# Graph network on one core: order of the first loads, and size of the pieces in which the aggregation tables are zeroed

**Profile.** The page is one execution under the profiler, slowest core; times in us unless marked ns, Lnnn a source line. Parts: engine busy times, 40 slices in busy tenths (PEclk is TensorE's granted clock), DMA queues, the critical chain, the costliest instruction groups (busy, mean ns, idle before and its releaser), DMA issues. The chain is left out here.

```text
span 5044.2 us, 85240 instructions
## 1 busy us (share of the span) xinstructions
PE 3587.7 (71%) x14952; PEld 2267.7 (45%) x14955; DVE 3320.4 (66%) x9089; ACT 1762.1 (35%) x5462; POOL 2869.7 (57%) x2337
## 2 busy tenths in 40 slices
PE   0578677676899999962683896777777767139992
PEld 0344322222576666652572564444444335126662
DVE  4665576667788888864345565777787777215555
ACT  1344344344222222231001462666566665101110
POOL 1666588688788888813331236777777771442220
PEclk9999888778899999986556997776677786569996
DMA  9577677677677777773233443444444441322225
GB/s 294 99 129 124 108 120 118 94 118 110 109 117 117 113 115 110 111 226 81 86 92 125 119 119 87 119 117 118 117 121 118 118 118 27 121 96 63 63 63 171
DMA packets 441770, 578.98 MB, mean 115 GB/s; under 512 B 63973, under 2 KB 382908, under 8 KB 439221
## 3 DMA queue, kind: packets, MB, share of 16 engines
q0 software_dynamic: 185920, 285.92, 32.5%
q1 hardware_dynamic: 247038, 259.00, 18.5%
q10 hardware_dynamic: 8716, 33.03, 1.6%
HBM read 317.74 MB, written 260.83 MB: 115 GB/s over the span
## 5 line engine op out<-in xcount | busy, mean ns | idle before, releaser
L330 POOL DMA_INDIRECT agg<-rows,idx x880 | 1525.9, 1734 | 460.2 <-ACT rows L308 204.2
L2664 POOL DMA_INDIRECT ring<-projected,ix x832 | 814.0, 978 | 253.6 <-issue 230.7
L2954 PE MATMUL pa<-weighted,one_hot 128*128 128x264 f32 x1760 | 744.4, 549 | 292.5 <-DVE weighted L2796 282.2
L343 PE MATMUL pr<-XN,mt 128*128 x1760 | 661.6, 464 | 21.0 <-ACT rows L308 0.5
L2954 PEld LDWEIGHTS pa<-weighted,one_hot 128*128 128x128 f32 x1760 | 383.7, 253 | 553.2 <-issue 263.1
L1815 POOL DMA_INDIRECT expert_out<-yo,row_i x190 | 182.9, 962 | 553.3 <-DVE row_i L1864 498.2
L314 ACT ACTIVATE mt<-pm 128x128 f32<-128x128 f32 x880 | 241.8, 275 | 720.1 <-PE pm L352 710.0
L308 ACT ACTIVATE rows<-pr 128x260 f32<-128x260 f32 x880 | 340.6, 387 | 364.4 <-PE pr L343 251.2
L2805 DVE TENSOR_TENSOR XN<-pa,XN 128x264 f32 x880 | 376.4, 428 | 88.2 <-PE pa L2954 62.0
L2796 DVE TENSOR_TENSOR weighted<-ring,step_weight 128x264 f32<-128x264 f32 x880 | 366.2, 421 | 78.8 <-issue 75.5
L2884 ACT ACTIVATE one_hot<-distance,ones 128x128 f32<-128x128 f32 x880 | 353.4, 402 | 157.7 <-PE pa L2954 135.2
(11 more groups left out here) (388 smaller groups left out, 6120.8 us busy)
## 6 DMA issues: line engine op xcount, KB each, us to landing
src_rows<-srows SPq DMA_DIRECT2D x110, 512.0 KB
agg<-WS ACTq DMA_DIRECT2D x16, 1625.0 KB, 27.4
agg_in<-agg SPq DMA_DIRECT2D x40, 650.0 KB, 7.4
xi<-expert_in SPq DMA_DIRECT2D x190, 128.5 KB, 2.2
y_in<-expert_out SPq DMA_DIRECT2D x30, 640.0 KB, 7.0
expert_in<-zrow SPq DMA_DIRECT2D x25, 642.5 KB, 5.8
agg<-rows,idx POOLq DMA_INDIRECT x880
ring<-projected,ix POOLq DMA_INDIRECT x832
```

Of the source, the lines that this page charges most:

```text
L330: pool.indirect_dma_start(out=self.g.agg[a][:, :], out_offset=bass.IndirectOffsetOnAxis(ap=self.IDX[:, h, j:j + 1], axis=0), in_=self.R[:, ...
L343: pe.matmul(self.pr[:, j % 2, 0:GW], self.MT[:, j % 4, :], cut(self.g.XN, at * GW, [1, GW]), start=True, stop=True).then_inc(self.s_r, 1)
L2664: pool.indirect_dma_start(out=cut(RG, (b * U + j) * XW, [1, XW]), out_offset=None, in_=flat(g.xp, 0, [XW, NP], [1, XW]), in_offset=bass.In ...
L2954: pe.matmul(pa[:, j % 4, 0:AW], OH[:, j % 4, :], PR[:, j % 4, :], start=True, stop=True).then_inc(s_pa, 1)
```

**Starting point.**

- measured, median of 3: 5053.85 us (5049.46 to 5063.78)
- profiled execution: 5046.38 us, its span 5044.2 us
- busy: PE, DVE, POOL, ACT: 71%, 66%, 57%, 35%
- DMA share and GB/s, 0 to 30.3 us: 0.82, 257
- DMA share and GB/s, 58 to 73.5 us: 1.00, 421
- DMA share and GB/s, 73.5 to 98 us: 1.01, 395
- zeroing DMAs: 16 of 1625 KB, median 27.4 us from issue to landing

**Reference program.**

```python
edge_index = jnp.stack([src, dst])      # 106250 edges, sorted by dst
xn = _layernorm(x, axis=-1)             # x is 6250 x 256, float32
x = x + _L0_gnn_ref(xn, ..., edge_index) + _L0_mix_ref(xn[None], ...)[0]
x = x + _L0_ffn_ref(_layernorm(x)[None], ...)[0]
xn = _layernorm(x, axis=-1)
x = x + _L1_gnn_ref(xn, edge_index, ...) + _L1_mix_ref(xn[None], ...)[0]
x = x + _L1_ffn_ref(_layernorm(x)[None], ...)[0]
# in _L0_gnn_ref:
dst = edge_index[0]
nbr = edge_index[1]
agg = jax.ops.segment_sum(x[nbr], dst, num_segments=n)
```

**Patch.** The last targets are read first of all, from the input, into the first row of `g.srci`, whose last two entries are set by a memset. X is no longer loaded in the first stage but at the start of the second, from ACT's queue ahead of the zeros, and VectorE waits for it before `bn_stats`. The zeros are written from 650 columns of WS (2,600 bytes in a partition) read five times, in place of 3,250 columns (13,000 bytes) read once; the number of DMAs and their bytes stay.

```diff
@@ setup_phase, sync
-                for t in range(0, FULL, 12):
-                    sp.dma_start(g.X[:, t:t + 12, :],
-                                 x[t * P:(t + 12) * P, :].rearrange("(t p) d -> p t d", p=P)).then_inc(s_in, 16)
-                sp.wait_ge(s_x0, 1)
-                sp.dma_start(g.X[0:REST, FULL, :], x[FULL * P:N, :]).then_inc(s_in, 16)
+                sp.dma_start(g.srci[0:1, 0:E // P], dst[0:E // P * P].rearrange("(o t p) -> o t p", o=1, p=P)[:, :, P - 1],
+                             allow_slow_non_contiguous=True).then_inc(s_edge, 16)
...
-                sp.wait_ge(s_in, 16 * (FULL // 12 + 1))
-                sp.wait_ge(s_edge, 64)
+                sp.wait_ge(s_edge, 80)
@@ setup_phase, gpsimd and vector
+                pool.memset(g.srci[0:1, E // P:ET], PAD_NODE)
...
-                dve.memset(cut(g.WS, 0, [1, ZC]), 0.0).then_inc(s_z, 1)
+                dve.memset(cut(g.WS, 0, [1, ZC // ZPIECES]), 0.0).then_inc(s_z, 1)
@@ constants
-ZPARTS = 4
+ZPARTS, ZPIECES = 4, 5
@@ steps_phase
-        lrow = sb("last_dst", [1, ET], I32)
+        lrow = g.srci[0:1, 0:ET]
@@ sync
-                sp.dma_start(lrow[:, :], flat(g.edst, P - 1, [ET, 1], [P, ET]),
-                             allow_slow_non_contiguous=True).then_inc(s_in, 16)
@@ scalar
+                for t in range(0, FULL, 12):
+                    act.dma_start(g.X[:, t:t + 12, :],
+                                  x[t * P:(t + 12) * P, :].rearrange("(t p) d -> p t d", p=P)).then_inc(s_in, 16)
+                act.dma_start(g.X[0:REST, FULL, :], x[FULL * P:N, :]).then_inc(s_in, 16)
+                zw = ZC // ZPIECES
                 for a in range(AGGS):
                     for z in range(ZPARTS):
-                        act.dma_start(flat(g.agg[a], z * ZC, [ZPARTS * ZC, P], [1, ZC]), cut(g.WS, 0, [1, ZC])).then_inc(g.s_agg, 16)
+                        act.dma_start(flat(g.agg[a], z * ZC, [ZPARTS * ZC, P], [zw, ZPIECES], [1, zw]),
+                                      cut(g.WS, 0, [0, ZPIECES], [1, zw])).then_inc(g.s_agg, 16)
@@ vector
-                dve.wait_ge(s_in, 16)
                 dve.tensor_scalar(out=wrow[:, :], in0=lrow[:, :], scalar1=7, scalar2=None,
                                   op0=ALU.logical_shift_right).then_inc(s_row, 1)
...
+                dve.wait_ge(s_in, 16 * (FULL // 12 + 1))
                 for t in range(T):
                     last = dve.bn_stats(out=ST[:, t, :], in_=g.X[:, t, :])
```

More of the change, by code:

```diff
@@ L84, in _, with setup_phase @@
                     pool.sem_clear(s)
[L87 to L91, removed]
+def setup_phase(nc, g, src, dst):
+    names = ["s_iota", "s_pad", "s_f", "s_z", "s_blk", "s_const"]
+    with phase(nc, names, ["s_edge"]) as (held, sems):
+        s_iota, s_pad, s_f, s_z, s_blk, s_const, s_edge = sems
         blk_i = held.enter_context(nc.sbuf_tensor(own(nc, "blk_i"), [P, P], I32))
@@ L128, in _ @@
             def _(dve):
-                dve.memset(g.X[:, FULL:T, :], 0.0).then_inc(s_x0, 1)
-                dve.memset(cut(g.WS, 0, [1, ZC]), 0.0).then_inc(s_z, 1)
+                dve.memset(g.X[:, FULL:T, :], 0.0)
+                dve.memset(cut(g.WS, 0, [1, ZC // ZPIECES]), 0.0).then_inc(s_z, 1)
                 dve.memset(cut(g.XN, D, [GW, T], [1, 1]), 1.0)
@@ L737 @@
 PAIRS = len(SHIFTS)
-ZPARTS = 4
+ZPARTS, ZPIECES = 4, 5
 ZC = -(-NP * GW // P // ZPARTS)
-assert ZC * ZPARTS * P == NP * GW and GW <= ZC <= 2 * (PAIRS + 1) * P
+assert ZC * ZPARTS * P == NP * GW and ZC % ZPIECES == 0 and GW <= ZC // ZPIECES <= 2 * (PAIRS + 1) * P
 TURNED = [0, 1, 2, 3, 4, 8, 12, 16]
@@ L1108, with steps_phase @@
 SCOLS = SROWS // P
-def steps_phase(nc, g):
+def steps_phase(nc, g, x):
     names = ["s_iota", "s_row", "s_bc", "s_sb", "s_k", "s_tk", "s_gf", "s_tp", "s_out", "s_fin", "s_pk", "s_rf", "s_ne", "s_pen",
@@ L3078, in gnn_kernel @@
             g.vs = sb0("vs", [P, 2])
-            setup_phase(nc, g, x, src, dst)
-            steps_phase(nc, g)
+            setup_phase(nc, g, src, dst)
+            steps_phase(nc, g, x)
             graph = Graph0(nc, g, mix0)
```

**Predicted.** It took the 16 DMA engines, writing zeros at 410 GB/s, as the limit over the first 131 us. A 45 us gain shrank to ends near 100 or 112, weighed to about 24 us: 5030 us, range 5008 to 5045.

**After the run.** New time over old: 1.0017, so close to no change.

The changed kernel takes 5069.52 us (median of 20 runs, 5056.63 to 5077.74) against 5058.36 us (5049.46 to 5072.0) before: ratio 1.0017, 95% interval 1.0009 to 1.0025, so 11 us slower by the medians. The forecast was 5030 us, 24 us faster than the 5053.85 us that it started from.

A forecast was written before the change was run, and what follows sets the result against it.

The forecast's parts named there:

- the early part: First stage ends near 11 us in place of 30; chain from last targets to gathered edges starts near 12, ends near 52.
- 27.7 us wait for the last targets: VectorE released only at 58.07: 832 pieces of 4 bytes, 52 per engine, about 0.5 us apiece, one zero piece ahead of each.
- X landing 16 us after its issue: X, 6.4 MB, now loaded in the second stage, lands about 16 us after its issue, in time for the statistics.
- the hold of ACT: If ACT's issue of five times as many zero pieces waits for room, its square root comes late: end near 112, gain 19 us.
- the end without a hold, near 100: Zeros need about 64 us at 410 GB/s, from about 27 us on, and share engines with small writes: end near 100, not 85.
- The way to the slower side: Smaller zero pieces run well below 410 GB/s and hold ACT: stage ends near 133 us, kernel about 5057 us; chance slower 0.05.
- the 45 us of the chain: Gathered edges near 52 us, then 32.6 us as before to the stage's end near 85: gain of 45 us, not expected whole.
- what the stage gained: Later stages wait only for the end of this one, so the stage's gain should reach the kernel's end.

**Why the prediction was wrong.**

**The main cause.** Zeroing the tables in pieces of 2,600 bytes keeps ACT in the issue of the zeros until 124.83 us (98.89 us of issue, 27.11 before), and the square root and the 17 us of normalizing stand behind that. The next stage starts at 142.84 us in place of 130.75. With the new order of loads kept and the zeros in whole pieces of 13,000 bytes, it started at 120.49 and the kernel took 0.9986 of the time before (0.9977 to 0.9995); with the small pieces it takes 1.0017 (1.0009 to 1.0025). With ACT's work given to VectorE and the small pieces kept, the next stage started at 123.66: 15 of these 19 us are the work that stood behind the issue, 4 an issue that was over sooner. (That kernel as a whole took 1.0069 of the time before, 1.0054 to 1.0083, for a loss in a later loop whose cause is open.)

**Right: the early part.** The forecast read the 27.7 us wait for the last targets as one zero piece passed ahead of each 4-byte piece. The queues passed 585 and 585 packets in 16 us of that stretch. It put the end of the first stage near 11 us and the gathered edges near 52; the stage ended at 11.0, and no packet of the gathers came later than 50 us. VectorE turned to the edges only at 57.95, because of X: the forecast had X landing 16 us after its issue, but VectorE had it only 30.6 us after (11.02 to 41.60), and 16.4 us of statistics on X come first.

**Wrong: the hold of ACT.** The step that failed is "its square root comes late, and the last 17 us ... hang on it: end near 112, a gain of 19 us". The mechanism was named, and its size was off by 31 us: the square root was put near 95, about when 64 us of zeros at 410 GB/s would be over, and it came at 126.16. Three things made the hold longer; the sizes of the last two are estimates.
- The 4-byte writes of the step tables ran beside the zeros. From 77 to 110 us the two queues passed 2399 and 2401 packets, and the DMA engines moved 188 GB/s. With the three tables written in 28-byte rows, that stretch moved 382 GB/s, ACT's issue ended at 101.6, and the next stage started at 119.62; the kernel took 0.9999 of the time before (0.9988 to 1.0011). This is the largest part of the error, 23 us.
- Small pieces go slower even almost alone: 374 GB/s, against 420 GB/s in whole pieces. At 26.6 MB that is 8 us, by 26.6/0.374 less 26.6/0.420.
- From 30 to 41 us, while the end of X, the first zeros and an earlier table of 896 4-byte entries were on their way, the engines moved only 114 GB/s. Against 410 GB/s that is 8 us. Whether the 4-byte entries are the cause there was not tried.

Together this is more than 31 us, because ACT was not held to the very end: the last zeros were written at about 139 us, 14 us after its issue was over.

**Wrong: the end without a hold, near 100.** The forecast gave the small writes after the gathers some 15 us more for sharing the engines with the zeros. They had taken 26 us alone; among the zeros of the changed kernel they took 62 us and landed at 122.2, so that the next stage could not have started before about 125 even with ACT free. Among whole zero pieces they took 61 us, and there they ended the stage (next stage at 120.49). So the forecast's 24 us was a mean of two ends, near 100 and near 112, of which neither came about. The hold grew with the pieces, 41.44, 61.66 and 98.89 us for one, two and five. The way to the slower side, small pieces well below 410 GB/s and ACT held until they are nearly all written, was written down with an end at 133 and a chance of 5%; it happened, at 142.84.

**Missed: small pieces bring the table writes in among the zeros.** With the pieces alone, in the old order, VectorE had the last targets 18 us and the edges 20 us earlier, and ACT's square root came 11 us earlier than before. The kernel still took 1.0011 of the time before (1.0002 to 1.002), and the next stage started at 136.58, because the table writes, which had run after the zeros (26 us), now ran among them (52 us) and landed at 133.3. Moving a chain of small writes earlier moved it into the zeros.

**How far the gain goes.** None of these kernels had the 45 us of the chain in full. With whole pieces and the tables in rows, VectorE and ACT were done at about 82 us, but the penalty table landed only at 105.8, some 5 us behind the last zeros: next stage at 109.04, 0.9982 of the time before (0.9972 to 0.9992). Nor did what the stage gained always reach the end, as the forecast had it: with the tables in rows and small pieces the stage was 11 us shorter than before and the kernel took the same time; 7 of the 11 us went into putting the rows in order again ahead of the second layer's loop, and the rest is open.

**What to carry to other kernels.**

Ask of every DMA issued from an engine that also computes how many pieces it makes: the issue itself can hold the engine for nearly as long as the pieces take to drain (98.89 of some 113 us here), and what stands behind it in program order waits. Where a queue of bulk pieces and a queue of tiny ones run together, smaller bulk pieces can let the tiny ones through sooner (the last targets came 18 us earlier), but the tiny ones can halve the rate of the bulk (374 GB/s almost alone, 188 together). Making the tiny writes fewer took 23 us off the stage here; the kernel kept less of that (1.0017 to 0.9999 of the time before), since the rows have to be put in order again. When an early wait is removed, follow the moved work to the traffic that it now meets.

**What was not expected of the hardware.**

- The issue can cost the engine more than a first look shows. The Trainium skill ("DMA: Bandwidth & Descriptors", "Issuing engines are not separate DMA queues") calls the time to initiate a DMA usually small beside the DMA itself; here 16 DMAs held ACT for 98.89 us of the 113 us until the last of their zeros was written.
- One zero piece, with the small piece that passed beside it, took 0.23 us of an engine with 2,600 bytes (33 us x 16 engines / 2338 pieces, which is 6.08 MB), 0.32 us with 6,500 bytes (33 us x 16 / 1645) and 0.51 us with 13,000 bytes (23 us x 16 / 722): five times the bytes for a little over twice the time. Whole pieces lose next to nothing to such company, 415 GB/s against 420 almost alone; small ones lose half, 188 GB/s against 374. Why the small write hides behind a long piece and not a short one was not tried.
- The Trainium skill ("DMA: Bandwidth & Descriptors", "Rules for kernel authors") says that a strided last dimension makes one descriptor for each element. The trace agrees: the packets of these small tables were 4-byte ones, 2392 under 512 bytes in 33 us.
